# The feed-forward's down projection taken with its columns on the partitions, in a fused two-layer kernel

**Profile.** One profiled execution on the slowest core, in us unless ns is written; L12 is line 12 of the kernel. 1 busy time (PEld: TensorE's weight loads), 2 busy tenths in 40 slices (PEclk: granted clock), 3 DMA queues, 4 the chain that ended last, 5 costly groups with the idle time before them and its releaser, 6 DMA issues.

```text
span 472.5 us, 6126 instructions
## 1 busy us (share of the span) xinstructions
PE 427.6 (90%) x1930; PEld 317.8 (67%) x1934; DVE 310.6 (66%) x645; ACT 286.1 (61%) x489; POOL 181.8 (38%) x201
## 2 busy tenths in 40 slices
PE   5974598989987999989899999989899999999995
PEld 2632466857665767767577867767577888888885
DVE  3579568688886466676866665676876664554643
ACT  5267665777687356467577456467577465555542
POOL 8021153346443432434452732434452434435330
PEclk9998599999989999999989999999989999999998
DMA  7422032011000000000000000000000000000001
GB/s 239 121 92 88 22 89 63 28 52 38 1 0 1 24 0 0 2 22 2 0 0 1 24 0 1 1 22 2 1 1 1 0 1 1 1 0 1 1 0 46
DMA packets 14768, 11.73 MB, mean 25 GB/s; under 512 B 1424, under 2 KB 11920, under 8 KB 14736
## 3 DMA queue, kind: packets, MB, share of 16 engines
q1 hardware_dynamic: 14496, 11.32, 8.0%
q10 hardware_dynamic: 240, 0.02, 0.0%
HBM read 10.28 MB, written 1.05 MB: 24 GB/s over the span
## 4 chain that ended last, share of the span: by engine, by line
PE 51%; DVE 13%; ACT 12%; issue 7%; POOL 0%; ACTq 0%; DVEq 0%
PE down_ps L1128 6%; PE down_ps L1129 5%; PE down_ps L1130 5%; PE gate_ps L1128 5%; PE up_ps L1128 5%; PE up_ps L1130 5%; PE up_ps L1129 5%; PE gate_ps L1130 5%; PE gate_ps L1129 5%; DVE silu L925 4%; ACT h_hi L616 3%; ACT silu L622 2%; DVE hid L885 1%; ACT L622 1%; DVE lnx L838 1%
## 5 line engine op out<-in xcount | busy, mean ns | idle before, releaser
L525 POOL TENSOR_TENSOR h_lo<-silu,h_hi 128x512 fp32r<-128x512 f32 x102 | 136.1, 1336 | 190.2 <-ACT h_hi L616 190.2
L616 ACT ACTIVATE h_hi<-silu 128x512 fp32r<-128x512 f32 x156 | 98.4, 631 | 115.5 <-DVE silu L925 114.0
L925 DVE TENSOR_TENSOR silu<-silu,up_ps 128x512 f32<-128x512 f32 x156 | 106.6, 684 | 92.6 <-PE up_ps L1130 61.6
L622 ACT ACTIVATE silu<-gate_ps 128x512 f32<-128x512 f32 x156 | 91.6, 587 | 26.3 <-PE gate_ps L1130 18.5
L1128 PE MATMUL up_ps<-xT_hi,wx_hi 128*128 128x512 f32 x144 | 60.8, 422 | 9.0 <-DVE silu L925 9.0
L1128 PE MATMUL gate_ps<-xT_hi,wx_hi 128*128 128x512 f32 x140 | 62.2, 444 | 4.2 <-ACT silu L622 4.2
L913 DVE TENSOR_TENSOR h_lo<-silu,h_hi 128x512 fp32r<-128x512 f32 x54 | 37.2, 688 | 34.3 <-ACT h_hi L616 34.0
L1129 PE MATMUL up_ps<-xT_lo,wx_hi 128*128 128x512 f32 x144 | 58.1, 404 | 0.0
L1130 PE MATMUL up_ps<-xT_hi,wx_lo 128*128 128x512 f32 x144 | 58.1, 403 | 0.0
L1128 PE MATMUL down_ps<-h_hi,wx_hi 128*128 128x512 f32 x144 | 58.0, 402 | 0.0
L1129 PE MATMUL down_ps<-h_lo,wx_hi 128*128 128x512 f32 x144 | 57.4, 399 | 0.0
(11 more groups left out here) (205 smaller groups left out, 633.9 us busy)
## 6 DMA issues: line engine op xcount, KB each, us to landing
stage<-in_L_cond_Wg SPq DMA_DIRECT2D x8, 256.0 KB, 3.1
stage<-in_L_cond_Wu SPq DMA_DIRECT2D x8, 256.0 KB, 2.7
stage<-in_L_cond_Wd SPq DMA_DIRECT2D x8, 256.0 KB, 3.1
xin<-in_x SPq DMA_DIRECT2D x4, 256.0 KB, 2.8
out<-x_all SPq DMA_DIRECT2D x4, 256.0 KB, 2.3
x_all<-in_L_ffn_w SPq DMA_DIRECT2D x2, 256.0 KB, 3.4
b_bc<-in_L_ffn_b SPq DMA_DIRECT2D x1, 256.0 KB, 5.1
g_bc<-in_L_ffn_ln_g SPq DMA_DIRECT2D x1, 256.0 KB, 5.5
```

The lines of the kernel that those rows point to most:

```text
L525: pool.tensor_tensor(h_lo[:, g % RING, :], prod[:, g % 3, :], h_hi[:, g % RING, :].bitcast(F32), ALU.subtract).then_inc(lo_pool_ok, 1)
L616: act.activation(h_hi[:, g % RING, :], prod[:, g % 3, :], ACT.Copy).then_inc(hi_ok, 1)
L622: act.activation(silu[:, g % 3, :], gate_ps[:, g % 2, :], ACT.Silu).then_inc(silu_ok, 1)
L925: dve.tensor_tensor(prod[:, g % 3, :], silu[:, g % 3, :], up_ps[:, g % 2, :], ALU.mult)\
```

**Starting point.**

| | before |
|---|---|
| median of the runs | 477.12 us |
| the profiled execution's own time | 474.37 us |
| its span (first to last instruction) | 472.5 us |
| PE busy (TensorE, products) | 427.6 us, 90%, x1930 |
| DVE busy (VectorE) | 310.6 us, 66% |
| ACT busy (ScalarE) | 286.1 us, 61% |
| POOL busy (GpSimd) | 181.8 us, 38% |
| mean granted TensorE clock | 0.964 |
| a ScalarE copy of 128x512 out of PSUM (L611) | 599 ns |

**Reference program.**

```
def _L1_ffn_ref(x, w_gate, w_up, w_down):
    gate = jnp.einsum('bsd,hd->bsh', x, wg)      # 128 -> 384
    up = jnp.einsum('bsd,hd->bsh', x, wu)
    h = jax.nn.silu(gate) * up
    return jnp.einsum('bsh,dh->bsd', h, wd)      # 384 -> 128
x = x + _L0_ffn_ref(_L0_cond_ref(x, ...), ...)
x = x + _L1_ffn_ref(_L1_cond_ref(x, ...), w_gate, w_up, w_down)
```

**Modification.** The down projection of the feed-forward uses the weights as the stationary operand, as the experts do: one `three` per chunk over 512 columns, with the model width on the partitions. ScalarE copies the bank into `fT` (`ffn_take`; for the last tile into `acc`), TensorE transposes its four blocks into `bank_b` (`bank_a` for the last tile; `turn_back`), and VectorE adds that bank to the rows (`output`). In tiles 1 and 2 the transposes stand at slot 21 and the add at slot 22; for the last two tiles they stand at the end. `last_user` and a new count, `out_ok`, replace the order of reads that went through `read_ok`, and the store waits for `out_ok`.

```diff
+TURN_BACK_SLOT = 21
+ADD_SLOT = 22
...
+        def ffn_out(t):
+
+            return fT[:, :] if t < NT - 1 else acc[:, :]
...
-                sp.wait_ge(read_ok, TAKEN[t, "ffn"])
+                sp.wait_ge(out_ok, t + 1)
...
+            def ffn_take(t):
+                act.wait_ge(down_ok, LAST_OF[t, "ffn"] + 1)
+                if t < NT - 1:
+                    at_least(act, fps_ok, t)
+                else:
+                    act.wait_ge(ylo_ok, NT)
+                act.activation(ffn_out(t), down_ps[:, BANK[t, "ffn"], :], ACT.Copy).then_inc(fT_ok, 1)
...
+                    if 0 < t < NT - 1 and DUE[g - 2] < LAST_OF[t - 1, "ffn"] <= DUE[g - 1]:
+                        ffn_take(t - 1)
...
             mixture_high(NT - 1)
+            ffn_take(NT - 2)
             for g in range(BASE[NT], CHUNKS):
                 gate_silu(g)
                 high(g)
+            ffn_take(NT - 1)
...
             def output(t):
 
-                dve.wait_ge(down_ok, LAST_OF[t, "ffn"] + 1)
+                dve.wait_ge(fps_ok, t + 1)
                 dve.wait_ge(x1kept, t + 1)
                 rows = x1_all[:, t * NBLK:(t + 1) * NBLK, :]
-                dve.tensor_tensor(rows, down_ps[:, BANK[t, "ffn"], :].rearrange("p (j d) -> p j d", j=NBLK), rows,
-                                  ALU.add).then_inc(read_ok, 1)
+                bank = bank_a if t == NT - 1 else bank_b
+                dve.tensor_tensor(rows, bank[:, :].rearrange("p (j d) -> p j d", j=NBLK), rows, ALU.add)\
+                    .then_inc(out_ok, 1)
...
+                    if 0 < t < NT - 1 and pos == ADD_SLOT:
+                        output(t - 1)
...
-            output(NT - 2)
             for g in range(BASE[NT], CHUNKS):
                 multiply(g)
                 if by_dve(g):
                     low(g)
+            output(NT - 2)
             output(NT - 1)
...
+                            at_least(pe, out_ok, t - 1)
...
-                if g == FIRST_OF[k]:
-                    at_least(pe, read_ok, bank_free(k))
+                user = last_user(k)
+                if g == FIRST_OF[k] and user is not None:
+                    if user[1] == "ffn":
+                        pe.wait_ge(fT_ok, user[0] + 1)
+                    else:
+                        pe.wait_ge(read_ok, TAKEN[user])
                 if kind == "expert":
                     e, f = c // FC, c % FC
                     if f == 0 and t == 0:
                         expert_split(pe, e)
                     a = 2 * F + f * P
-                    ins = three(down_ps[:, BANK[k], :], wx_hi[:, e, a:a + P], wx_lo[:, e, a:a + P], h_hi[:, n, :],
-                                h_lo[:, n, :], f == 0, f == FC - 1)
+                    w = wx_hi[:, e, a:a + P], wx_lo[:, e, a:a + P]
+                    first, last = f == 0, f == FC - 1
                 else:
-                    for j in range(NBLK):
-                        ins = three(down_ps[:, BANK[k], j * D:(j + 1) * D], h_hi[:, n, j * P:(j + 1) * P],
-                                    h_lo[:, n, j * P:(j + 1) * P], wf_hi[:, 2, c * P:(c + 1) * P],
-                                    wf_lo[:, 2, c * P:(c + 1) * P], c == 0 and j == 0, c == GC - 1, shared=True)
-                ins.then_inc(down_ok, 1)
+                    w = wf_hi[:, 2, c * P:(c + 1) * P], wf_lo[:, 2, c * P:(c + 1) * P]
+                    first, last = c == 0, c == GC - 1
+                three(down_ps[:, BANK[k], :], *w, h_hi[:, n, :], h_lo[:, n, :], first, last).then_inc(down_ok, 1)
+
+            def turn_back(t):
+                pe.wait_ge(fT_ok, t + 1)
+                if t < NT - 2:
+                    pe.wait_ge(z_ok, NBLK * (t + 2) + NBLK)
+                bank = bank_a if t == NT - 1 else bank_b
+                for j in range(NBLK):
+                    ins = pe.transpose(bank[:, j * P:(j + 1) * P], ffn_out(t)[:, j * P:(j + 1) * P], ident[:, :])
+                ins.then_inc(fps_ok, 1)
...
+                    if 0 < t < NT - 1 and pos == TURN_BACK_SLOT:
+                        turn_back(t - 1)
...
+            turn_back(NT - 2)
             downs(BASE[NT], CHUNKS - 1)
+            turn_back(NT - 1)
```

More of the change, by code:

```diff
@@ L104, in build, with last_user @@
     BANK = {k: 1 if k == (NT - 2, "ffn") else 0 if k[1] == "ffn" else k[1] % 2 for k in FIRST_OF}
-    TAKEN = {k: n + 1 for n, k in enumerate(sorted(LAST_OF, key=LAST_OF.get))}
-    def bank_free(k):
+    TAKEN = {k: n + 1 for n, k in enumerate(sorted((q for q in LAST_OF if q[1] != "ffn"), key=LAST_OF.get))}
+    def last_user(k):
         earlier = [q for q in FIRST_OF if BANK[q] == BANK[k] and FIRST_OF[q] < FIRST_OF[k]]
-        return TAKEN[max(earlier, key=FIRST_OF.get)] if earlier else 0
+        return max(earlier, key=FIRST_OF.get) if earlier else None
     DUE = []
@@ L248, in build @@
         neg_f32 = acc[0:NB, 0:NB * P].rearrange("p (b q) -> p b q", b=NB)
+        fT = sb("fT", [P, TT])
         y_hi = sb("y_hi", [P, TT], F32R)
@@ L342, in build @@
         ylo_ok = sem("ylo_ok")
+        fT_ok = sem("fT_ok")
+        fps_ok = sem("fps_ok")
+        out_ok = sem("out_ok")
         stored = sem("stored")
@@ L960, in take @@
                     if first < LAST_OF[k] <= last:
-                        (output(k[0]) if k[1] == "ffn" else mix(*k))
+                        mix(*k)
             def tile(t, ahead):
@@ L1124, in layer0, with three @@
                     ins.then_inc(x1T_ps, 1)
[L1126 to L1130, removed]
+            def three(dst, w_hi, w_lo, m_hi, m_lo, first, last):
+                pe.matmul(dst, w_hi, m_hi, start=first, stop=False)
+                pe.matmul(dst, w_hi, m_lo, start=False, stop=False)
+                return pe.matmul(dst, w_lo, m_hi, start=False, stop=last)
             def gate_up(g):
```

**Outcome.** The kernel now needs 0.69% less time.

| | before | after |
|---|---|---|
| median of the runs (20 each) | 476.40 us (472.84 to 477.97) | 472.36 us (469.71 to 474.99) |
| ratio | | 0.9931, 95% interval 0.9904 to 0.9958 |
| the profiled execution's own time | 474.37 us | 473.35 us |
| its span | 472.5 us | 471.5 us |
| PE busy | 427.6 us, x1930 | 424.0 us, x1838 |

A forecast was written before the change was run, and what follows sets the result against it. It took TensorE, 90% busy over the span, to bound the kernel. About 1.8 us gained over two tiles and net 0.2 us at the end made about 2 us less: 475.2 us, range 473.2 to 477.5.

The forecast's parts named there:

- the burst of down projections in tiles 1 and 2: First two feed-forward chunks, after which VectorE waits 3.05 us for the up product: the whole 1.24 us should move the tile forward.
- the third chunk of a tile: After it TensorE waits 0.98 us for VectorE's product anyway, so nothing was counted for its gain.
- the price of turning the result back: Four transposes a tile, in a stretch where TensorE never pauses: each tile pays 0.60 us, drain included.
- about 1.8: Net gain in us claimed for two tiles, beside at least 0.65 us a tile.
- 1.1 us won: At the end, gate products freed of 1.9 us behind three chunks then wait for y_lo, done at 457.83.
- 0.9 lost: Behind the last low half, before the add: products, ScalarE, transposes and hand-overs make 2.6 us against a 1.71 us wait.

**Why the prediction was right in direction and too small.**

- The main cause of the gain is the burst of down projections in tiles 1 and 2 (a tile is measured from its copy into `xT_hi` to the next one). Two feed-forward chunks stand there with one expert's down projection between them, TensorE works through them without a pause, and VectorE has to wait for the up product behind them. Three products of 512 columns take 0.70 us where twelve of 128 took 1.32, so VectorE's wait fell from 3.05 to 1.78 us, and each of the two tiles is 1.27 us shorter. Shown: with only these two chunks put back to narrow products, the new layout and all else kept, both tiles took 105.99 us as before the change, and the time was level with before (ratio 0.9999, 0.996 to 1.0038). With the wide products tile 1 took 104.72 us; tile 2 also took 104.72 in the run with only the last tile put back, where the granted clock did not fall in it. The prediction had this term as 1.24 us, and it was right.
- The prediction counted nothing for the third chunk of a tile, and that was right: TensorE waits there for VectorE's layer-norm, and that wait grew from 0.98 to 1.62 us, by as much as the chunk gave back. With the third chunk alone in narrow products tile 2 took 104.75 us. The traces alone leave a false reading open, since three chunks of 0.62 us less 0.60 for turning the result back also make 1.26; that run excludes it, and so does the one with the transposes issued twice.
- The step that failed is the price of turning the result back, the four transposes a tile. It was put as 0.60 us a tile, "in a stretch where TensorE never pauses". TensorE indeed does not pause there, but the transposes, 0.36 us of its time, lengthen the tile by nothing: with the transposes issued twice TensorE worked 0.43 us more and tile 1 took 104.74 us instead of 104.72. A TensorE without pauses is not a TensorE that sets the pace. There it runs up to two chunks ahead of the chain of silu and product, which stands still while ScalarE loads GELU's table, does GELU and loads the silu table back:

```profile
218.73 0.60 ACT L633 ACTIVATE silu<-gate_ps 128x512 f32<-128x512 f32 x1
220.23 0.63 ACT L627 ACTIVATE h_hi<-silu 128x512 fp32r<-128x512 f32 x1 [0.90 <-DVE silu L948]
220.88 1.28 ACT L604 ACT_TABLE_LOAD   x1
222.17 2.20 ACT L604 ACTIVATE hid<-hid 128x512 f32<-128x512 f32 x4
224.38 1.28 ACT L633 ACT_TABLE_LOAD   x1
225.68 0.60 ACT L633 ACTIVATE silu<-gate_ps 128x512 f32<-128x512 f32 x1
```

  In this timeline of the changed kernel nearly 7 us pass between two silu starts (218.73 to 225.68), and the extra work of TensorE that was put there, up to 0.79 us, came free. Over two tiles the wrong term hid 1.2 us of the gain.
- The sum had a slip that made up for part of this by luck. Its own terms, 1.24 less 0.60 us, give 1.3 us for two tiles, and it carried "about 1.8" with no term for the difference. Measured are 1.27 a tile, 2.5 for two. With the turning back at nothing and the rest as it stood, the forecast would have been 2.7 us less, 474.4 us, and still 2.1 us above the median measured; the points below say where that lies.
- The Trainium skill, page Perfetto Trace Analysis, section Optimization Strategy, says that the most-contended engine can change between regimes of a kernel, so that gaps are to be looked at within the regime. The trace agrees: in the burst VectorE waited 3.05 us for TensorE, some 7 us later TensorE waited 0.98 us for VectorE.
- The end was foreseen as 1.1 us won and 0.9 lost, net 0.2 won. Measured: 0.82 won and not 1.1, because the third chunk now waits 0.86 us for GpSimd's low half and the gate products start behind it, 0.37 us after the low half of y is done; and about 0.75 lost, because the hand-overs of the chain are 0.02 to 0.14 us each, 0.22 together and not 0.7, while the products with their drain are 0.95 and not 0.70. With the last tile put back to rows, the way from the last low half to the last add fell from 2.45 to 1.71 us. Net 0.1 won.
- In sum the traces give 1.27 twice and 0.1, 2.6 us. Another 0.4 us lies in the last store: from the start of the last add to the end of the span it is 3.6 to 3.7 us after the change, in the four experiments too, and 4.1 in the one trace before it. The prediction had no term for it. Since the change the store of the tile before leaves 2 to 3 us ahead of the last one and not 9.3; whether that is the reason was not tried. Together 3.0 us, inside the 2.0 to 4.6 us that the ratio allows.
- The range was also set around a median of three runs, 477.12 us. Over 20 runs before has 476.40, 0.7 us lower, and spreads from 472.84 to 477.97. A sum of 3.0 us would have given 474.1 from the first and 473.4 from the second. The remaining 1.0 us to 472.36 is not placed. The lowest runs of both kernels lie 3.1 us apart and the highest 3.0, as the traces have it, so it is likely how many runs fell at either end of the spread; whether the change alters where the clock falls was not tried.

**What to carry to other kernels.**

Price a change of TensorE's work stretch by stretch, by who waits behind it: in the burst that VectorE waited for, the 1.24 us counted in full; before a wait for VectorE (0.64 us), and in the shadow of table loads on ScalarE (0.79 us), it counted nothing, whatever TensorE's busy share says. Here 512 columns a product beat four times 128 by almost a factor of two, whichever operand was stationary in the narrow ones, and turning the result back cost nothing in such a shadow; at the very end, where nothing hid it, the direct form was 0.75 us shorter. Where a kernel spreads by 1%, compare the same instruction's distance from the start of its tile in both traces; where the clock did not fall, equal code agreed here to a few hundredths of a microsecond.

**What the runs showed of the hardware.**

Narrow products cost more than their columns: one of 128 columns took 0.110 us from start to start (1.32 us for twelve) and one of 512 took 0.233 us, each with a weight load of its own, so a quarter of the columns cost nearly half the time. The Trainium skill, page TensorE: Matmul & The Clock Gate, section Back-to-back issue gap, gives 81 and 131 ns for streams of a weight load and a product; these rows show more at both widths, and for this kernel the measured numbers decide.

In the six traces tiles of the same code differ in length where the granted clock falls; for the other runs this is not shown. In the run with the narrow third chunk, the columns being stretch, PE, PEld, DVE, ACT and POOL busy, clock, DMA:

```profile
160.00:175.50 15.50, 14.54 (x65) 9.75 (x63) 8.96 (x18) 7.57 (x13) 6.46 (x13) 1.00 0.06 19
175.50:178.90 3.40, 3.40 (x10) 2.83 (x10) 0.00 (x0) 0.60 (x1) 1.68 (x3) 0.51 0.00 0
178.90:190.00 11.10, 10.98 (x52) 7.81 (x52) 8.97 (x16) 5.55 (x9) 3.97 (x3) 1.00 0.00 0
```

TensorE had been busy for 14.54 of 15.50 us. The clock then fell to half, 1.2 GHz, and VectorE, waiting for TensorE, did nothing until it rose again (0.00 us busy); its next product came 1.46 us late, and the tile took 106.19 us in place of 104.72. Such a fall costs what the stretch makes of it. In the changed kernel a fall from 291.4 to 294.8 (clock 0.50), just ahead of the burst of tile 2, left that tile at 105.91 us, against 104.72 in the run with only the last tile put back, and so hid nearly its whole gain in that trace. In the kernel before, two falls cost nothing at all; VectorE was busy for 3.30 and 3.16 of their 3.40 us, and TensorE had been busy for 1.81 of the 3.9 us ahead of the first and for 2.06 of the 4.2 us ahead of the second:

```profile
237.40:240.80 3.40, 3.40 (x8) 2.73 (x9) 3.30 (x8) 2.02 (x4) 2.05 (x2) 0.51 0.00 0
343.20:346.60 3.40, 3.25 (x8) 2.57 (x9) 3.16 (x8) 1.96 (x4) 2.24 (x2) 0.51 0.00 0
```

Tiles 1 and 2 took 105.99 and 105.98 us with them, and 105.99 twice in the run with the first two chunks narrow, which had no fall there. Tile 0, the same code in all six traces, took 102.2 to 105.7 us.
